# One-core fusion kernel: the second half's keys computed between the gather's products, constant products taken away, attention sums in another order

## The chip, the cores and the metric

The kernel runs on one core of one Trainium2 chip. The metric is the device time of one execution in microseconds, as the median of several. The program is written engine by engine: PE (TensorE), ACT (ScalarE), DVE (VectorE), POOL (GpSimd) and SP, which issues most of the DMAs, each have a list of instructions in a fixed order, and wait for each other by semaphores only.

## What is computed

The reference runs three layers on eight images of 64 tokens (one image is one attention window) and eight texts of 32 tokens, 192 features each. Cut to what matters here:

```
# token layer
x = layernorm(patches @ patch_w + b) * g + b + pe
identity = x
x = gelu(x @ ff1 + b) @ ff2 + b
q, k, v = x @ qkv_w + qkv_b                       # 12 heads of 16
x = softmax(q k^T * 16**-0.5) v @ proj_w + proj_b + identity
x = gelu(x @ ff1 + b) @ ff2 + b + x
h = concat(x, txt)                                # 8 images x 96 tokens
# attention layer: 10 selected tokens per image alone need a result
xn = layernorm(h)
q, k, v = xn @ Wqkv + b
p = softmax((xn @ sel_w + sel_b) / temperature)[..., 1]
idx = top_k(p over the sequence of 96 tokens, 10)
y = xn ; y[idx] += (causal_attention(q, k, v)[idx] @ out_w + out_b) * p[idx]
h = h + y
# expert layer: a shared expert and 16 routed ones, 4 chosen per token
h = h + experts(layernorm(h))
```

## The kernel before

The work runs in stages, most of them in two halves of four images, so that one half's products stand beside the other's copies. Most products are done with operands split in a high and a low part, five products for one; the helpers `w_still` (L545 to L549) and `x_still` (L572 to L576) do that. The order on each engine is written out by hand.

PE's list also holds *constant products*: `keep_busy(site, out)` (L582) multiplies a constant tile `filler` into a bank that nobody reads, as many times as the table `FILL` says for that site. They compute nothing of the result.

**Window attention.** There are six blocks of probabilities, numbered 0 to 5: three for each half. For each, DVE takes the maximum, PE adds it (`take_maxima`, L673), ACT does exp (`window_exp`, L1203), DVE sums and inverts (`window_norm`, L1574 and L1576), POOL multiplies (L491), PE turns the block (`turn_prob`, L682), ACT copies it to `probT` (`prob_out`, L1208), PE multiplies it by the values (`window_values`, L692), and ACT copies the result (`head_rows`, L1218 and L1222). Then PE projects the half (`project`, L703 to L705), DVE adds the residual (L1582), and PE turns x (`turn_x`, L604 and L605). `values(1)` on DVE (L1559, four additions) writes the values of the second half, which `window_values(3)` to `(5)` read. `take_maxima` and the blocks' banks are shared, so a block is turned in the bank in which its scores stood.

**The picks and the gather.** In the attention layer PE computes the selection logits, `qv` (queries and values of a token, `token_rows`, L572 to L576, one image at a time, copied by ACT, L1306) and the keys (`keys(hf)`, L545 to L549; chunk 0 is copied to `akT` by ACT, `keys_chunk0`, L1291; chunk 1 comes with the logits). From the probabilities `psel` DVE finds the ten largest of each image (L1744 to L1757, `pickT`), PE turns that (L876), DVE copies it (`pick`), PE ranks it with a triangular product (L880), and DVE makes the one-hot tile `hot` (L1767). Behind the rank product stand two products of `avb_all` and `out_w` (L888, the value bias through the output weights; each is two records in the trace) and two that write the query bias (L891). The gather then picks the queries: for both chunks of 96 features and all eight images one product of `qv` and `hot` (L899, 10 columns, two records each), with a constant product ahead of every odd image. After it come the turning of `hotp` (L904), eight products with the causal mask into banks 0 and 4 (L914), and the scores (L924). The causal ones wait for `ak_even` (ACT's two key copies), since the keys of the second half stand in bank 4. DVE spreads the gathered queries to `aq_blk` (L1778) ahead of the scores.

ACT does, after `hot`: `hot_heads` (L1339), the weight splits of experts 0 and 1 (`first_split`, L1302) and the down weights (L1345), and then waits for the scores' maxima. POOL subtracts after each split (L531), and SP then loads experts 2 and 3 into the place.

The expert stage from some 116 us to the end is a loop of products that fills PE.

Of the kernel before, what the change touches and what calls it, by code (L numbers as in the profile page):

```python
# [28 lines left out]
DIM, HEADS, HEAD = 192, 12, 16  # L29
# [8 lines left out]
T2, H2N = IMAGES * TOK, HALF_IMG * TOK  # L38
# [3 lines left out]
CH = 96  # L42
CHH = CH // HEAD
SLOTS = IMAGES * PICKED
# [9 lines left out]
AQKV = 3 * DIM + 2  # L54
# [32 lines left out]
def build(nc, d):  # L87
    with ExitStack() as ctx:
# [451 lines left out]
        def _(pe):  # L540
# [37 lines left out]
            def keep_busy(site, out):  # L578


                for k in range(FILL[site]):
                    mm(out[:, :], filler[:, 0:128], filler[:, :], start=True, stop=True)  # L582
# [94 lines left out]
            def turn_prob(i):  # L677

                hf, j = i // 3, i % 3
                pe.wait_ge(s["s_norm"], i + 1)  # L680
                for b in range(HALF_IMG):
                    last = tr(bank[4 * hf + j][:, 128 * b:128 * b + 128],  # L682
                              prob[:, hf, j, 128 * b:128 * b + 128], c("ident"))
                last.then_inc(s["pT_ps"], 1)

            def window_values(i):

                hf, j = i // 3, i % 3
                pe.wait_ge(s["pT_done"], i + 1)
                pe.wait_ge(s["v_done"], 4 * hf + 4)  # L690
                for b in range(HALF_IMG):
                    last = mm(bank[4 * hf + j][0:64, 128 * b:128 * b + 128],  # L692
                              v_blk[:, HALF_IMG * hf + b, j, :], probT[:, hf, j, 128 * b:128 * b + 128],
                              start=True, stop=True)
                last.then_inc(s["o_ps"], 1)
# [85 lines left out]
            turn_prob(3)  # L781
            window_values(2)
            window_values(3)
            keep_busy("prob4", bank[3])
            turn_prob(4)
            pe.wait_ge(d_proj, 16)
            project(0)
            turn_prob(5)
# [54 lines left out]

            ff_out2(1, 0)
# [28 lines left out]
            keys(1)  # L873
            keep_busy("pickT", bank[3])
            pe.wait_ge(s["pickT_done"], 1)
# [8 lines left out]
            pe.wait_ge(s["av_done"], 8)  # L884
            pe.wait_ge(d_aq, 16)
            pe.wait_ge(s["avb_done"], 2)
            for ch in range(2):
                mm(bank[7][0:SLOTS, 0:DIM], avb_all[:, ch, :], out_w[:, ch, :], start=(ch == 0), stop=False,  # L888
                   skip_group_check=True)
# [4 lines left out]
            for ch in range(2):  # L894
                for b in range(IMAGES):
                    if b % 2:
                        keep_busy("gather", bank[2])
                    at = PICKED * b
                    last = mm(bank[(3, 6)[ch]][0:CH, at:at + PICKED], qv[:, b, CH * ch:CH * ch + CH], hot[:, b, :],  # L899
                              start=False, stop=True, skip_group_check=True)  # L900
                last.then_inc(s["aq_ps"], 1)
# [258 lines left out]
        def _(act):  # L1160
# [113 lines left out]
            prob_out(3)  # L1274
            head_rows(2)
            load_table(ACT.Gelu_apprx_tanh, 2)
            head_rows(3)
            prob_out(4)
# [56 lines left out]
            keys_chunk0(1)  # L1335
# [6 lines left out]
            first_split(0)  # L1342
            first_split(1)
# [127 lines left out]
        def _(dve):  # L1471
# [167 lines left out]
            values(1)  # L1639
            window_norm(4)  # L1640
            window_norm(5)
            residual(0)
# [479 lines left out]
```

## Time and profile before

| | |
|---|---|
| median of three runs | 218.96 us (218.49 to 219.30) |
| the profiled execution | 218.63 us |
| its span, first to last instruction | 216.8 us |
| PE busy | 207.6 us (96%), 1425 records |
| DVE, ACT, POOL busy | 147.5, 117.0, 36.5 us |
| granted TensorE clock, mean | 0.999 |

All numbers below are microseconds from the start of the span of the profiled execution, unless marked otherwise. A row of a timeline is a run of equal instructions; its length goes from the first start to the last end, and an end of a product lies about 0.17 after the moment at which the next may start, so that starts are what to subtract. In square brackets stands how long the engine was idle before, and what released it.

### The profile page before, as it was taken

The page shows a single profiled execution, that of the slowest core. Times are in us where ns is not written, and L with a number is a line of the kernel's source. Part 1 is how long each engine was busy: PE and PEld are TensorE (multiplying, and loading weights), DVE is VectorE, ACT ScalarE, POOL GpSimd, SP SyncE. Part 2 cuts the span into 40 slices and gives each one's busy share as a digit, 9 for nine tenths or more (in the row PEclk, how much of TensorE's full clock was granted, in tenths as well). Part 3 has the DMA queues.
Part 4 walks back from the last instruction along what each step waited for, and adds up shares of the span by engine and source line. Part 5 has one row for each costly group of instructions (what it writes and reads, how often), then busy time and mean ns, then how long its engine had stood idle before and what let it go on. Part 6 is the DMA issues. An engine that isn't in the chain of part 4 may idle for free.

```text
span 216.8 us, 4296 instructions
## 1 busy us (share of the span) xinstructions
PE 207.6 (96%) x1425; PEld 190.6 (88%) x1431; DVE 147.5 (68%) x413; ACT 117.0 (54%) x246; POOL 36.5 (17%) x63
## 2 busy tenths in 40 slices
PE   7999999999999999999999999999999999999993
PEld 3988999888899978786887998999999999999992
DVE  0288967873566464545385799787777777777773
ACT  2157934668643856615335657365655555555552
POOL 8011006553761036040040000000000000000000
PEclk9999999999999999999999999999999999999999
DMA  6998000000000000030000001556444444454303
GB/s 216 403 413 249 0 2 5 0 3 0 3 0 0 0 5 0 2 100 0 0 3 0 0 18 32 186 153 185 145 148 140 140 139 142 139 139 139 91 0 109
DMA packets 10081, 18.69 MB, mean 86 GB/s; under 512 B 1425, under 2 KB 4641, under 8 KB 10066
## 3 DMA queue, kind: packets, MB, share of 16 engines
q1 hardware_dynamic: 9344, 16.76, 25.0%
q10 hardware_dynamic: 722, 1.74, 2.1%
q8 instruction: 9, 0.15, 0.3%
q14 instruction: 6, 0.05, 0.1%
HBM read 17.85 MB, written 0.64 MB: 85 GB/s over the span
## 4 chain that ended last, share of the span: by engine, by line
PE 82%; DVE 11%; ACT 2%; issue 2%; POOL 1%; DVEq 0%; POOLq 0%
PE bank L545 7%; PE bank L546 7%; PE bank L548 6%; PE bank L547 6%; PE bank L549 6%; PE bank L582 4%; PE bank L713 4%; PE bank L1044 3%; PE bank L1054 3%; PE bank L1050 3%; PE bank L1045 3%; PE bank L1046 3%; PE bank L692 2%; PE bank L663 2%; PE bank L593 2%
## 5 line engine op out<-in xcount | busy, mean ns | idle before, releaser
L1412 ACT ACTIVATE hid_s<-hid 128x384 fp32r<-128x384 f32 x34 | 17.9, 525 | 25.4 <-DVE hid L1883 25.1
L1402 ACT ACTIVATE silu<-bank,expert_raw 128x384 f32<-128x384 f32 x34 | 19.7, 579 | 10.4 <-PE bank L549 10.4
L1865 DVE SCALAR_TENSOR_TENSOR gated<-bank,expert_raw,silu 128x384 f32<-128x384 f32 x32 | 19.6, 614 | 7.6 <-PE bank L549 7.3
L1889 DVE TENSOR_TENSOR hid_s<-hid,hid_s 128x384 fp32r<-128x384 f32 x34 | 18.6, 552 | 7.8 <-ACT hid_s L1412 7.7
L545 PE MATMUL bank<-tA,ug_w 128*128 128x384 f32 x68 | 23.1, 340 | 0.1
L546 PE MATMUL bank<-tA,ug_w 128*128 128x384 f32 x68 | 22.9, 337 | 0.0
L548 PE MATMUL bank<-tB,ug_w 128*128 128x384 f32 x68 | 22.9, 337 | 0.0
L547 PE MATMUL bank<-tA,ug_w 128*128 128x384 f32 x68 | 22.9, 336 | 0.0
L549 PE MATMUL bank<-tB,ug_w 128*128 128x384 f32 x68 | 22.9, 336 | 0.0
L1883 DVE TENSOR_TENSOR hid<-w_all,gated 128x384 f32<-128x384 f32 x28 | 15.5, 552 | 0.1
L1175 ACT ACTIVATE act<-bank,cols 128x256 f32<-128x256 f32 x24 | 11.1, 472 | 8.0 <-PE bank L567 4.4
L545 PEld LDWEIGHTS bank<-tA,ug_w 128*128 128x128 f32 x68 | 12.8, 188 | 1.1 <-DVE hid L1865 0.4
L548 PEld LDWEIGHTS bank<-tB,ug_w 128*128 128x128 f32 x68 | 12.8, 188 | 0.0
L549 PEld LDWEIGHTS bank<-tB,ug_w 128*128 128x128 f32 x68 | 12.8, 188 | 0.0
L546 PEld LDWEIGHTS bank<-tA,ug_w 128*128 128x128 f32 x68 | 12.8, 188 | 0.0
L547 PEld LDWEIGHTS bank<-tA,ug_w 128*128 128x128 f32 x68 | 12.8, 188 | 0.0
L582 PE MATMUL bank<-filler 128*128 128x512 bf16 x28 | 10.7, 451 | 1.5 <-DVE filler L1474 1.5
L1044 PE MATMUL bank<-hid_s,dn_w 128*128 128x384 f32 x32 | 10.9, 340 | 0.5 <-issue 0.5
L1050 PE MATMUL bank<-hid_s,dn_w 128*128 128x384 f32 x33 | 11.0, 338 | 0.0
L1855 DVE TENSOR_TENSOR ug_w<-expert_raw,ug_w 128x512 fp32r<-128x512 f32 x15 | 10.2, 683 | 1.0 <-ACT ug_w L1394 0.9
L1045 PE MATMUL bank<-hid_s,dn_w 128*128 128x384 f32 x32 | 10.9, 340 | 0.0
L1046 PE MATMUL bank<-hid_s,dn_w 128*128 128x384 f32 x32 | 10.8, 338 | 0.0
(356 smaller groups left out, 546.0 us busy)
## 6 DMA issues: line engine op xcount, KB each, us to landing
w_all<-routing_weights SPq DMA_DIRECT2D x14, 384.0 KB, 3.7
expert_raw<-in_experts SPq DMA_DIRECT2D x17, 256.0 KB, 3.7
expert_raw<-in_experts SPq DMA_DIRECT2D x17, 97.0 KB, 2.0
patches<-in_patches SPq DMA_DIRECT2D x3, 384.0 KB, 7.6
ff_raw<-in_ff ACTq DMA_DIRECT2D x1, 768.0 KB, 7.4
kv_raw<-in_kv SPq DMA_DIRECT2D x1, 578.0 KB, 11.7
patch_w<-in_patch_w ACTq DMA_DIRECT2D x2, 288.0 KB, 4.1
ff_raw<-in_ff SPq DMA_DIRECT2D x1, 576.0 KB, 8.6
```

What stands on the lines that cost most here:

```text
L545: mm(out, wA, aA, start=start, stop=False)
L546: mm(out, wAl, aA, start=False, stop=False)
L547: mm(out, wA, aAl, start=False, stop=False)
L548: mm(out, wBl, aBh, start=False, stop=False)
L549: return mm(out, wB, aB, start=False, stop=True)
L582: mm(out[:, :], filler[:, 0:128], filler[:, :], start=True, stop=True)
L1044: mm(sumA[part], dn_w[p][:, DOWN_HI["A"]], hi, **kw)
L1050: mm(sumB[part], dn_w[p][:, B_BOTH], hid_s[p][:, 0, H2N * part:H2N * part + H2N], **kw)
L1402: a(silu[hf][:, :], bank[3 + 2 * hf][:, 0:H2N], ACT.Silu, bias=expert_raw[:, p, BU:BU + 1]).then_inc(s[f"silu{hf}"], 1)
L1412: a(hid_s[p][:, 0, H2N * hf:H2N * hf + H2N], hid[hf][:, :], ACT.Copy)\
L1865: v.scalar_tensor_tensor((hid if first else gated)[hf][:, :], bank[4 + 2 * hf][:, 0:H2N], expert_raw[:, p, BG:BG + 1], silu[hf][:, :], ALU ...
L1889: v.tensor_tensor(hid_s[p][:, 1, tok], hid[hf][:, :], f(hid_s[p][:, 0, tok]), ALU.subtract)\
```

## The change

Three things are changed, and none of what is computed.

1. Window attention. DVE does `values(1)` after the sums of blocks 4 and 5 and not before them. PE turns block 4 directly after block 3 and ahead of `window_values(2)`, and block 5 ahead of `project(0)` instead of behind it. ACT's copy of block 4 stands ahead of `head_rows(2)`. The constant products at `prob3` and `prob4` are gone.
2. Picks. The two `avb_all` products stand ahead of the turning of the picks, with their waits (for the last `qv` copy among them). Two constant products stand at `hot` instead, behind the rank product.
3. Gather. `keys(1)` is gone from its place behind `token_rows(7)`. Its five products stand one each ahead of images 1, 3, 5, 7 of chunk 0 and image 1 of chunk 1, and the eight constant products there are gone. ACT's copy of these keys moves behind `first_split(0)`.

```diff
 FILL = {
-    ... "prob3": 1, ... "prob4": 1, ... "hot": 0, ...
+    ... "prob3": 0, ... "prob4": 0, ... "hot": 2, ...
@@ PE, window attention
             turn_prob(3)
+            turn_prob(4)
             window_values(2)
             window_values(3)
-            keep_busy("prob4", bank[3])
-            turn_prob(4)
+            turn_prob(5)
             pe.wait_ge(d_proj, 16)
             project(0)
-            turn_prob(5)
             window_values(4)
@@ PE, picks and gather
+            def late_keys(k):
+
+                tok = slice(H2N, T2)
+                w, x = ((kv_w[:, 0, 0:CH], tA[:, 0, tok]), (kv_w[:, 1, 0:CH], tA[:, 0, tok]),
+                        (kv_w[:, 0, 0:CH], tA[:, 1, tok]), (kv_w[:, 1, AQKV:AQKV + CH], tB[:, tok]),
+                        (kv_w[:, 0, AQKV:AQKV + CH], tB[:, tok]))[k]
+                return mm(bank[4][0:CH, 0:H2N], w, x, start=(k == 0), stop=(k == 4), skip_group_check=True)
             token_rows(7)
-            keys(1)
             keep_busy("pickT", bank[3])
+            pe.wait_ge(s["av_done"], 8)
+            pe.wait_ge(d_aq, 16)
+            pe.wait_ge(s["avb_done"], 2)
+            for ch in range(2):
+                mm(bank[7][0:SLOTS, 0:DIM], avb_all[:, ch, :], out_w[:, ch, :], start=(ch == 0), stop=False,
+                   skip_group_check=True)
             pe.wait_ge(s["pickT_done"], 1)
...
             keep_busy("hot", bank[5])
-            pe.wait_ge(s["av_done"], 8)
-            pe.wait_ge(d_aq, 16)
-            pe.wait_ge(s["avb_done"], 2)
-            for ch in range(2):
-                mm(bank[7][0:SLOTS, 0:DIM], avb_all[:, ch, :], out_w[:, ch, :], start=(ch == 0), stop=False,
-                   skip_group_check=True)
...
                 for b in range(IMAGES):
-                    if b % 2:
-                        keep_busy("gather", bank[2])
+                    if b % 2 and ch == 0:
+                        late_keys(b // 2)
+                    elif b == 1:
+                        late_keys(4).then_inc(s["ak_ps"], 1)
@@ ACT
             prob_out(3)
+            prob_out(4)
             head_rows(2)
             load_table(ACT.Gelu_apprx_tanh, 2)
             head_rows(3)
-            prob_out(4)
             prob_out(5)
...
             values_out(7)
-            keys_chunk0(1)
             act.wait_ge(s["hot_done"], 1)
...
             first_split(0)
+            keys_chunk0(1)
             first_split(1)
@@ DVE
             window_norm(3)
-            values(1)
             window_norm(4)
             window_norm(5)
+            values(1)
             residual(0)
```

On PE in window attention, `L682` being the turnings (four products a block), `L692` the values, `L703` the start of project:

```order
 L692 MATMUL bank<-probT,v_blk 64x128 x4
-L682 MATMUL bank<-const,prob 128x128 x4
-L582 MATMUL bank<-filler 128x512
-L682 MATMUL bank<-const,prob 128x128 x4
+L682 MATMUL bank<-const,prob 128x128 x12
 L692 MATMUL bank<-probT,v_blk 64x128 x8
-L582 MATMUL bank<-filler 128x512
 L682 MATMUL bank<-const,prob 128x128 x4
 L703 MATMUL bank<-proj_w,o 128x192
```

Blocks 2, 3 and 4 are now turned in a row (twelve products), and the block that is turned ahead of project is number 5 instead of 4.

On PE from the wait for the picks into the gather, before (`L549` the last of `keys(1)`, `L876` the turning of the picks, `L880` the rank product):

```order
L549 MATMUL bank<-tB,kv_w 96x384
L582 MATMUL bank<-filler 128x512
L876 MATMUL bank<-const,pickT 96x8
L582 MATMUL bank<-filler 128x512
L880 MATMUL bank<-pick,const 96x8
L888 MATMUL bank<-out_w,avb_all 80x192 x2
L891 MATMUL bank<-ones,rows 96x80 x2
L899 MATMUL bank<-hot,qv 96x10
L582 MATMUL bank<-filler 128x512
L899 MATMUL bank<-hot,qv 96x10 x2
```

and now (`L576` the last of `token_rows(7)`, `L885` the `avb_all` products, `L888` the turning, `L892` the rank product, `L849` a product of `late_keys`):

```order
L576 MATMUL bank<-kv_w,tB 96x384
L582 MATMUL bank<-filler 128x512
L885 MATMUL bank<-out_w,avb_all 80x192 x2
L888 MATMUL bank<-const,pickT 96x8
L582 MATMUL bank<-filler 128x512
L892 MATMUL bank<-pick,const 96x8
L582 MATMUL bank<-filler 128x512 x2
L897 MATMUL bank<-ones,rows 96x80 x2
L907 MATMUL bank<-hot,qv 96x10
L849 MATMUL bank<-tA,kv_w 96x384
L907 MATMUL bank<-hot,qv 96x10 x2
```

The keys left the place behind `token_rows(7)`, the `avb_all` products moved ahead of the turning, and a key product stands where the first constant one of the gather stood.

The end of the gather on PE now, from the fourth key product on (before, a constant product stood ahead of every odd image to the end):

```order
L849 MATMUL bank<-tB,kv_w 96x384
L907 MATMUL bank<-hot,qv 96x10 x2
L849 MATMUL bank<-tB,kv_w 96x384
L907 MATMUL bank<-hot,qv 96x10 x7
L912 MATMUL bank<-const,hotp 80x96
L922 MATMUL bank<-causal_r,hot_heads 124x96 x8
```

The last seven gather products have nothing between them.

## Rows read from the trace of the kernel before

**Rows 1.** The page: busy time of PE, and the chain by engine.
```profile
PE 207.6 (96%) x1425; PEld 190.6 (88%) x1431; DVE 147.5 (68%) x413; ACT 117.0 (54%) x246; POOL 36.5 (17%) x63
...
PE 82%; DVE 11%; ACT 2%; issue 2%; POOL 1%; DVEq 0%; POOLq 0%
```

**Rows 2.** The chain in order of time: start us, us, what.
```profile
1.46 3.56 PE bank L582 x8
...
47.08 0.60 ACT prob L1203
...
49.27 0.60 ACT probT L1208
```

**Rows 3.** Timeline of PE, window attention: start, us, instruction, idle before.
```profile
49.92 1.96 PE L692 MATMUL bank<-probT,v_blk 128*64 128x128 f32 x16 [0.41 <-ACT probT L1208]
51.81 0.39 PE L582 MATMUL bank<-filler 128*128 128x512 bf16 x1
52.04 0.60 PE L682 MATMUL bank<-const,prob 128*128 128x128 f32 x4
52.48 0.49 PE L703 MATMUL bank<-proj_w,o 128*128 128x192 f32 x2
...
54.43 0.60 PE L682 MATMUL bank<-const,prob 128*128 128x128 f32 x4
54.96 1.09 PE L692 MATMUL bank<-probT,v_blk 128*64 128x128 f32 x8
55.98 0.33 PE L604 MATMUL bank<-const,x 128*128 128x128 f32 x1
```

**Rows 4.** Timelines of DVE, POOL and ACT, window attention.
```profile
47.38 1.46 DVE L1559 TENSOR_TENSOR v_blk<-bank,rows 64x192 f32<-64x192 f32 x4
48.88 0.69 DVE L1574 TENSOR_REDUCE ssum<-prob 128x8 f32<-128x512 f32 x1
...
47.54 1.04 POOL L491 TENSOR_TENSOR prob<-prob,srec 128x512 f32<-128x512 f32 x1 [2.50 <-DVE srec L1576]
49.88 2.04 POOL L491 TENSOR_TENSOR prob<-prob,srec 128x512 f32<-128x512 f32 x2 [1.29 <-DVE srec L1576]
...
51.04 0.78 ACT L1222 ACTIVATE o<-bank 64x256 f32<-64x256 f32 x2 [0.69 <-PE bank L692]
```

**Rows 5.** The chain in order of time, picks and gather.
```profile
89.82 0.71 PE bank L888 x4
...
91.29 0.23 PE bank L582
...
91.78 0.23 PE bank L582
```

**Rows 6.** Timelines of PE and ACT, picks and gather.
```profile
87.65 0.33 PE L545 MATMUL bank<-tA,kv_w 128*96 128x384 f32 x1
87.83 0.33 PE L546 MATMUL bank<-tA,kv_w 128*96 128x384 f32 x1
87.85 0.49 ACT L1306 ACTIVATE qv<-bank 96x384 f32<-96x384 f32 x1 [0.48 <-PE bank L576]
...
89.02 0.21 PE L876 MATMUL bank<-const,pickT 8*96 8x8 f32 x1 [0.33 <-DVE pickT L1757]
...
89.67 0.86 PE L888 MATMUL bank<-out_w,avb_all 96*80 96x192 f32 x4
...
90.46 0.56 PE L891 MATMUL bank<-ones,rows 1*96 1x80 f32 x4
...
90.95 0.34 PE L899 MATMUL bank<-hot,qv 96*96 96x10 f32 x2
```

**Rows 7.** Weight loads of the bias rows, timeline; the weighted values in the chain.
```profile
90.46 0.41 PEld L891 LDWEIGHTS bank<-ones,rows 1*96 1x96 f32 x4 [0.27 <-issue]
...
104.07 1.57 PE bank L946 x16
```

**Rows 8.** Timeline of ACT behind the weight splits.
```profile
98.43 0.34 ACT L1351 ACTIVATE aprob<-bank,amax 124x96 f32<-124x96 f32 x1 [5.72 <-DVE amax L1792]
```

**Rows 9.** Windows: busy us by engine (instructions), PEclk, DMA share, GB/s.
```profile
48.20:51.60 3.40, 2.99 (x25) 2.67 (x25) 2.26 (x6) 2.64 (x6) 2.10 (x3) 1.00 0.00 0
91.00:95.00 4.00, 3.93 (x42) 3.56 (x42) 0.74 (x2) 1.71 (x4) 2.31 (x2) 1.00 0.17 39
95.00:99.40 4.40, 4.40 (x48) 2.83 (x47) 2.41 (x5) 0.97 (x7) 0.00 (x0) 1.00 0.31 88
```

6 rows, old and new, of the table FILL are left out of this document.

## The prediction

> **What bounds the kernel now.** I read the page first: PE is busy 207.6 of 216.8 us, and the chain that ended last is 82% PE and 11% DVE [rows 1]. So a product taken from PE counts where no other engine is waited for, and a step of DVE counts in the few places where PE stands. Then I followed the chain of waits through the two stretches that the change touches, and there the timelines of PE, ACT, DVE and POOL.
>
> In window attention the chain runs through exp, a head copy and the third `probT` copy of ACT [rows 2], and from 49.92 on through PE alone. PE stands idle for 0.41 us ahead of the products of `window_values(2)`, for that copy [rows 3]. POOL divides the block of probabilities of number 3 (counted from 0) from 47.54, and numbers 4 and 5 from 49.88 on. Number 4 is late because DVE sums it only after the four additions of `values(1)`: they take 47.38 to 48.84, though exp of that block ended at 47.68 [rows 2, 4].
>
> In the pick stretch the chain is DVE's while it finds the ten largest per image, and from 89.02 on PE's: small products, two `avb_all` products (0.71 in the chain), bias rows, and then pairs of gather products with a constant one between them, 0.50 us a period [rows 5]. While DVE picks, PE computes the keys of the second half (five products from 87.65) and then stands for 0.33 us [rows 6].
>
> **The window attention.** Before, from 49.92 on, PE's starts give: 16 records of values 1.89, the constant 0.23, turning 0.44, project 1.95, turning 0.53, values 1.02, and x is turned at 55.98 [rows 3]. (The 0.09 that a block of 64-column products costs at each change of shape is in these figures.) The other constant stands between two turnings ahead of the 0.41 of idle time, so it was free.
>
> After, DVE sums block 4 as soon as exp is done: 47.7 plus 0.69, 0.20 and hops of some 0.03 gives 48.6. POOL is free at 48.58 and divides it from 48.7 to 49.75 (1.04 each), number 5 until 50.8. `turn_prob(4)` then starts at 49.85. It is ahead of `window_values(2)`, whose copy is there at 49.87, so PE now waits for POOL instead of ACT, and the start of the chain moves only 0.07. From there: turning 0.53 with the shape change, values 1.89, turning 0.44, project 1.95, change 0.09, values 1.02. That puts the turning of x at 55.77, 0.2 us earlier: the second constant and 0.07, less one change of shape.
>
> What must not be late: `window_values(3)` needs `values(1)`, which DVE now does from 49.6 to 51.1; PE asks for it at about 51.25, a cover of only 0.15. `project(0)` needs the copy of head block 2; its products end at 51.4, two copies of 0.78 put it at 52.3, and PE comes to project at 52.7. The residual needs 0.56 on DVE after project and has a value block of 1.0 beside it. The `probT` copy of block 4 (0.6) moves ahead of the head copy on ACT, into the 0.69 in which ACT was idle [rows 4]. Bounds of this part: 0 (each new cover fails a little) and 0.45 (both constants count). I take 0.2. From there to the picks the chain is PE's products and the few DVE and POOL steps that wait for them (82% and 12% of it in all [rows 1]), so I pass it on whole.
>
> **The pick stretch.** The bias products wait for the last `qv` copy, which ends at 87.85 + 0.49 = 88.34 [rows 6]. PE sees that at 88.40, and the block of two takes 0.79 from its start to the start of what follows (89.67 to 90.46). So the turning of the picks, ready at 89.02, starts at 89.19: 0.17 late, on the path. I keep 0 to 0.3 for it. The rest of the pick chain is as long as before, and `hot` is there at about 90.5. PE comes there later: 89.65, 0.19 for the rank product, 0.46 for two constants, 0.09 change of shape and 0.49 for the bias rows give the first gather product at 90.85, against 90.95. That is 0.1 gained of the 0.79 moved; the two new constants and the late start take the rest.
>
> **The gather.** Eight periods of 0.50 take 4.0 us from 90.95 on [rows 5, 6]. What is a pair worth without its constant? It is four records, and no row shows four without a large product before them. The four loads of the bias row, also 96 columns wide, take 0.41, of which the last is 0.16: a step of 0.083, so a pair of 0.33 to 0.34 [rows 7]. The records of the later weighted values, with 60 columns instead of 10, come every 1.57/16 = 0.098, a pair of 0.39 [rows 7]; that is the upper end. A constant thus costs 0.16 in a pair, less than its 0.23, since the next load hides behind it. A key product streams for 0.175 (steps of the rows from 87.65), 0.05 less than the constant, so I take 0.105 for one; its bounds are 0 and 0.175. After: 8 x 0.34 + 5 x 0.105 = 3.25, against 4.0: a gain of 0.75. With the ends it is 8 x 0.39 + 5 x 0.175 = 4.0 (gain 0) and 8 x 0.33 + 0 = 2.65 (gain 1.35). The gather moves whole on the path, since DVE spreads the queries only when it ends.
>
> Behind it, the wait for the key copy is new. The fifth key product is at about 92.9; ACT, free from about 92 after its first weight split, copies from there for 0.58 to 93.85 (the PE row's own end, 0.33 after its start, comes first). PE asks at 94.1, so 0.25 covers it. The second split, and with it POOL's second subtraction and the load of expert 3, goes later by some 2.0 us; ACT had nothing to do for 5.72 us there [rows 8]. `aq_blk` is done 0.65 after the gather, beside the 0.96 of the causal products, as before.
>
> **The sum.** 0.2 + 0.1 + 0.75 = 1.05 us. The profiled execution took 218.63 (span 216.8 and 1.8 around it), so 217.6 for one like it. The median of the runs is 218.96, 0.33 higher; on that scale I predict 217.9. A measurement of this kernel tells 0.5%, 1.1 us, from no change: under 217.87 is faster, over 220.05 slower. The forecast lies on that line.
>
> **Rivals.** *The clock falls.* The granted clock reads 1.00 in all stretches shown [rows 9]. The change takes ten constant products away and adds two. What replaces them in the second half of the gather are 10-column products, four records in 0.34 us with hardly a column streaming, followed by eight causal ones; nowhere before do so many small products stand without a large one for 2 us at such a low stream. If the clock goes from 2.4 to 1.2 GHz there, the score products and start of the residual behind it, 95 to 99.4, in which PE is busy for 4.40 of 4.40 us [rows 9], would take up to twice as long. The first eight constants show that pace: 3.56 us, 0.445 each against 0.23 [rows 2, 5]. Half of that stretch slow costs 2.2, all of it 4.4; net of the gain, 217.9 + 2.2 = 220.1 to 222. It decides when the slow spell holds more than about 1 us of streams. For it: before, 91 to 95 and 95 to 99.4 had PE busy for 3.93 of 4.00 and 4.40 of 4.40 us [rows 9], and the first of them loses nearly half of its streams. Against it: in the idle 0.41 before 49.92 and 0.33 before 89.02 PE does nothing at all and the clock holds [rows 3, 6, 9]. Chance 0.16.
>
> The Trainium skill ("TensorE: Matmul & The Clock Gate", Part 1) says that "the default state is throttled, and activity releases the throttle". By that rule work without results can be worth its time, and taking it away would lead to the 220.1 and more of this rival instead of the 217.9. The trace agrees with it in its first products alone, which run at half pace; it has no spell of little work long enough to show the clock fall.
>
> *A new wait takes the place.* The key copy or `values(1)` comes last: covers of 0.25 and 0.15. A key product that costs 0.175 each, the bare pair at 0.39, or the picks late by 0.3 belong here too. Then the gain is 0.3 to 0.7 and the time 218.3 to 218.6. For it: every cover is thin. Against it: they shift with the work that they cover. Chance 0.27.
>
> *The small products run better than thought,* with the pair at 0.33, keys nearly free behind loads, and both constants of the attention counted: 1.3 to 1.7, 217.3 to 217.6. Chance 0.17.
>
> *The forecast,* 217.6 to 218.2: chance 0.40.
>
> **Chances and range.** Faster by over 0.5%: all of the third rival and 0.26 of the forecast's 0.40, and none else: 0.43. Slower: 0.12 of the clock rival, and 0.02 for what I don't see: 0.14. Same: 0.43. The likeliest case alone is 217.5 to 218.3; for 8 in 10 the range reaches up into the clock's and down into the third: 217.2 to 219.9.
>
> **What would show it.** In the changed profile: PE standing for POOL's `prob` before turning block 4, until about 49.85, and x turned near 55.8; the picks turned at 0.15 after DVE is done with them; the first gather product 0.3 (0.2 + 0.1) earlier in the span; 3.2 to 3.3 us from it to the turning of `hotp`, with bare pairs every 0.34; no wait for `akT` ahead of the causal products; PEclk at 1.00 throughout; and the rest of the span, from the first score product to the end, as long as before. A granted clock under 1.00 near 94 to 99, a wait for ACT ahead of the causal products, or a pair step near 0.4 would make it wrong.

## The result, and the profile after

The changed kernel takes 223.78 us, the median of 10 runs (222.50 to 229.88), against 219.16 for the kernel before, also of 10 runs (218.49 to 219.64). It is slower: the ratio is 1.0197, with a 95% interval of 1.0175 to 1.0219, so that it is slower is clear, and whether by as much as 2% is not. The three runs of the changed kernel over 228 us are left out of that ratio. They belong to this story all the same, since in all of its runs the clock fell and only the length of the slow spell differs. The profiled execution took 223.69 us, its span is 221.9.

The page, first the busy times, then the busy tenths of PE and the granted clock in 40 slices of 5.5 us:

```profile
PE 212.0 (96%) x1417; PEld 194.1 (87%) x1423; DVE 147.7 (67%) x413; ACT 117.0 (53%) x246; POOL 36.6 (16%) x63
...
PE   7999999999999998999999999999999999999993
...
PEclk9999999999999999955899999999999999999998
```

PE has eight instructions fewer than in [rows 1] and is busy 4.4 us longer. In the clock's row, three slices ahead of the last are not at 9: they are the eighteenth to the twentieth, from about 94 to 111 us. In PE's own row nothing shows there. Windows of the same kernel place it (length, PE, weight loads, DVE, ACT, POOL, clock, DMA share, GB/s):

```profile
92.00:94.00 2.00, 2.00 (x22) 1.96 (x20) 0.65 (x1) 0.56 (x2) 1.27 (x1) 0.93 0.00 0
94.00:96.00 2.00, 2.00 (x14) 2.00 (x14) 0.44 (x1) 1.01 (x3) 1.09 (x1) 0.50 0.50 139
96.00:102.00 6.00, 5.53 (x38) 3.65 (x38) 1.97 (x5) 1.12 (x7) 0.00 (x0) 0.50 0.14 44
102.00:108.00 6.00, 6.00 (x29) 4.92 (x29) 2.60 (x7) 1.89 (x7) 0.00 (x0) 0.55 0.00 0
```

The granted clock is 1.00 (2.4 GHz) to about 93.7 and 0.50 (1.2 GHz) from there on. The 0.93 of the first row means 0.14 x 2.00 = 0.28 us at half clock before 94.0. In the last row 0.45 x 2 x 6.00 = 5.4 us are at half clock, so the spell ends near 107.4. It lasts 13.7 us. It begins in a stretch in which PE is recorded as busy for all of its time.

PE's timeline from the picks to the end of the spell (start, length, instruction, idle before):

```profile
88.49 0.88 PE L885 MATMUL bank<-out_w,avb_all 96*80 96x192 f32 x4 [0.58 <-ACT qv L1314]
89.30 0.21 PE L888 MATMUL bank<-const,pickT 8*96 8x8 f32 x1
...
90.97 0.34 PE L907 MATMUL bank<-hot,qv 96*96 96x10 f32 x2
91.16 0.40 PE L849 MATMUL bank<-tA,kv_w 128*96 128x384 f32 x1
...
91.67 0.39 PE L849 MATMUL bank<-tA,kv_w 128*96 128x384 f32 x1
...
93.23 0.39 PE L849 MATMUL bank<-tB,kv_w 128*96 128x384 f32 x1
93.46 2.06 PE L907 MATMUL bank<-hot,qv 96*96 96x10 f32 x14
95.37 0.36 PE L912 MATMUL bank<-const,hotp 96*80 96x96 f32 x1
95.44 1.87 PE L922 MATMUL bank<-causal_r,hot_heads 96*124 96x96 f32 x8
97.23 0.58 PE L932 MATMUL bank<-akT,aq_blk 96*60 96x96 f32 x4
...
102.92 2.24 PE L938 MATMUL bank<-hx,const 96*96 96x192 f32 x6
104.95 1.03 PE L945 MATMUL bank<-const,aprob 124*96 124x124 f32 x4
...
107.06 0.97 PE L954 MATMUL bank<-aprobT,qv 96*96 96x60 f32 x8
107.86 0.59 PE L945 MATMUL bank<-const,aprob 124*96 124x124 f32 x4
```

The bare pairs (the 14 records from 93.46) take (95.37 - 93.46)/14 = 0.136 us a record on average. The clock was lost 0.26 us after they began, so the first few still ran at full clock, and the last ten take (95.37 - 93.77)/10 = 0.16 each:

```profile
93.77 1.75 PE L907 MATMUL bank<-hot,qv 96*96 96x10 f32 x10
```

The same places in the timeline of the kernel before, with the last row ahead of its window attention that both share:

```profile
46.55 0.70 PE L673 MATMUL bank<-smax,ident_r 128*128 128x512 f32 x2
...
94.96 0.26 PE L904 MATMUL bank<-const,hotp 96*80 96x96 f32 x1
...
95.97 0.38 PE L924 MATMUL bank<-akT,aq_blk 96*60 96x96 f32 x4
...
99.32 1.22 PE L930 MATMUL bank<-hx,const 96*96 96x192 f32 x6
100.73 0.63 PE L937 MATMUL bank<-const,aprob 124*96 124x124 f32 x4 [0.19 <-DVE aprob L1807]
...
102.12 0.86 PE L946 MATMUL bank<-aprobT,qv 96*96 96x60 f32 x8
102.81 0.59 PE L937 MATMUL bank<-const,aprob 124*96 124x124 f32 x4
```

And the rows of window attention of the changed kernel, of PE and of POOL:

```profile
46.81 0.70 PE L673 MATMUL bank<-smax,ident_r 128*128 128x512 f32 x2
...
50.06 0.66 PE L682 MATMUL bank<-const,prob 128*128 128x128 f32 x4 [0.51 <-POOL prob L491]
...
56.09 0.33 PE L604 MATMUL bank<-const,x 128*128 128x128 f32 x1
...
47.80 3.21 POOL L491 TENSOR_TENSOR prob<-prob,srec 128x512 f32<-128x512 f32 x3 [2.50 <-DVE srec L1584]
```

Starts subtracted from starts, the two executions compare as follows.

| stretch of PE | before | after | difference |
|---|---|---|---|
| span's start to the shared row L673 | 46.55 | 46.81 | +0.26 |
| to the first turning of x | 9.43 | 9.28 | -0.15 |
| to the first gather product | 34.97 | 34.88 | -0.09 |
| gather, to the turning of `hotp` | 4.01 | 4.40 | +0.39 |
| causal products, to the first score product | 1.01 | 1.86 | +0.85 |
| scores, to the start of the residual | 3.35 | 5.69 | +2.34 |
| to the first turning of `aprob` | 1.41 | 2.03 | +0.62 |
| to the first weighted values | 1.39 | 2.11 | +0.72 |
| to the second turning of `aprob` | 0.69 | 0.80 | +0.11 |
| sum | | | +5.05 |

That is the whole difference of the two profiled executions (223.69 - 218.63 = 5.06). The first line lies ahead of the change and varies from run to run. Everything lost lies inside the slow spell. At half clock the small products take twice as long (0.16 against the 0.081 that the bare records took at full clock, below); the stretches of the table grow by less than that.

### The profile page after: what moved, and what is told of

Its sections match the earlier page's. It is cut to its first block, busy times and chain, and to the rows that moved or that the text cites. A ratio compares the mean times of both kernels' runs of the same rounds, so it can differ in the third digit from the quotient of the medians.

```text
span 221.9 us, 4280 instructions
## 1 busy us (share of the span) xinstructions
PE 212.0 (96%) x1417; PEld 194.1 (87%) x1423; DVE 147.7 (67%) x413; ACT 117.0 (53%) x246; POOL 36.6 (16%) x63
## 4 chain that ended last, share of the span: by engine, by line
PE 81%; DVE 9%; DMA 2%; issue 2%; POOL 2%; ACT 2%; ACTq 1%; DVEq 0%; POOLq 0%
PE bank L545 7%; PE bank L546 6%; PE bank L548 6%; PE bank L547 6%; PE bank L549 6%; PE bank L713 4%; PE bank L1052 3%; PE bank L1062 3%; PE bank L1058 3%; PE bank L1053 3%; PE bank L1054 3%; DMA rows<-in_rows 2%; PE bank L692 2%; PE bank L938 2%; PE bank L663 2%
## 5 line engine op out<-in xcount | busy, mean ns | idle before, releaser
L549 PE MATMUL bank<-tB,ug_w 128*128 128x384 f32 x68 | 22.9, 336 | 0.0
L549 PEld LDWEIGHTS bank<-tB,ug_w 128*128 128x128 f32 x68 | 12.8, 188 | 0.0
L1402 ACT ACTIVATE ug_w<-expert_raw 128x512 fp32r<-128x512 f32 x15 | 9.3, 622 | 1.0 <-DMA expert_raw<-in_experts 0.6
```

Source lines behind the costliest of these rows:

```text
L549: return mm(out, wB, aB, start=False, stop=True)
```

## The experiments

"Held" means that the granted clock of an execution is at least 0.996; in the others it reads 0.984 or less, with a slow spell. It lasts some 7 us in the profiled execution of e5 and 27 in that of e6; the clock of 0.933 in four other executions of e6 means 2 x 0.067 x 230.5 = 31 us, an estimate. Which of the two an execution does is settled by chance in some kernels, so the share of runs that held is a result beside the time. The kernel before fell in one of 68 runs beside the experiments (226.38 us) and in none of the 10 beside the result. In the kernels that both hold and fall, the ratio compares the runs that held.

### Which of the parts loses the clock

**e1: the attention edit alone, on the kernel before.**

```diff
-    ... "prob3": 1, ... "prob4": 1, ...
+    ... "prob3": 0, ... "prob4": 0, ...
@@ PE, ACT and DVE of window attention as in the change; all behind it as before
```

> The edit in window attention alone (order of the sums, of the turnings and of the probT copy, two constant products gone), the picks and the gather as before. Theory 1 (the clock falls because of the picks and the gather): granted clock 1.00 throughout, and 0.15 us faster than before, as the turning of x came 0.15 earlier in the changed kernel once its later start of 0.26 is taken off. Theory 2 (each stretch that lost constant products costs the clock a part): the granted clock falls here too, some us slower.

Measured: 218.92 us (218.55 to 219.26, 10 runs, all held), ratio 0.9989 [0.9979, 0.9999]. The attention edit gains 0.24 us (0.02 to 0.46 by the interval), and alone it does not make the clock fall.

**e2: the edits of picks and gather alone, with the attention of before.**

```diff
-    ... "prob3": 0, ... "prob4": 0, ...
+    ... "prob3": 1, ... "prob4": 1, ...
@@ PE, ACT and DVE of window attention as before; picks and gather as in the change
```

> The edits in the picks and the gather alone, window attention as before. Theory 1: the clock falls as in the changed kernel, 4.6 to 5.0 us slower than before. Theory 2: it falls for a shorter time, 2 to 3 us slower.

Measured: 223.95, 222.86, 230.15 and 229.10 us. All four fell. The loss is in picks and gather.

**e3: the changed kernel with the constant products ahead of images 3, 5 and 7 of chunk 1 put back,** so that no pairs are bare.

```diff
                     elif b == 1:
                         late_keys(4).then_inc(s["ak_ps"], 1)
+                    elif b % 2:
+                        keep_busy("gather", bank[2])
```

> The changed kernel with the constant products put back ahead of images 3, 5 and 7 of the gather's second chunk, so that no pair stands bare. Theory 1a (what comes before the bare pairs lets the clock fall: in the changed kernel it fell 0.26 us after the last key product): it still falls near 93.7, 4.5 to 5.5 us slower than before. Rival 1b (the bare pairs are the cause, as the prediction had it): the clock stays at 1.00 and the kernel takes 218.9 to 219.2, 0.2 us less than before at most.

Measured: five of ten runs held, at 218.95 to 219.41, ratio 0.9996 [0.9982, 1.0009]; the others took 224.12, 224.26, 230.38, 230.40 and 230.42. So the bare pairs are not needed for the fall, but they make it surer. Neither expectation fits: the first had the clock fall always, the second never. The profiled execution held. Its gather, by PE's timeline:

```profile
91.16 0.34 PE L909 MATMUL bank<-hot,qv 96*96 96x10 f32 x2
91.35 0.40 PE L849 MATMUL bank<-tA,kv_w 128*96 128x384 f32 x1
...
91.87 0.40 PE L849 MATMUL bank<-tA,kv_w 128*96 128x384 f32 x1
...
93.94 0.38 PE L582 MATMUL bank<-filler 128*128 128x512 bf16 x1
...
94.44 0.38 PE L582 MATMUL bank<-filler 128*128 128x512 bf16 x1
...
95.27 0.26 PE L914 MATMUL bank<-const,hotp 96*80 96x96 f32 x1
```

A period with a key product is 0.52 us, one with a constant product 0.50. The gather takes 4.11, more than the 4.01 of before. With the clock held, five key products in the place of five constants gain nothing.

**e4: the changed kernel with three constant products instead of one in the wait for the last `qv` copy.**

```diff
-    ... "pickT": 1, ...
+    ... "pickT": 3, ...
```

> The changed kernel with three constant products instead of one in the wait for the picks, where PE was idle for 0.58 us; by their streams of 0.22 they end as the last qv copy does, so they cost nothing on the path. Theory 1a: with more work ahead of the gather the clock holds, or falls later and for a shorter time; if it holds, 218.4 to 218.7 (0.5 to 0.7 under before). Rival 1b: nothing changes in the bare pairs, so it falls as in the changed kernel, 223.8.

Measured: 224.04, 226.88, 228.29 and 228.80 us, all four fell (ratio 1.0404 [1.0361, 1.0448]). Work in the wait does not save the changed kernel.

**e5: the bare pairs alone.** On the kernel before, the constants ahead of images 3, 5 and 7 of chunk 1 are left out.

```diff
-                    if b % 2:
+                    if b % 2 and not (ch == 1 and b > 1):
                         keep_busy("gather", bank[2])
```

> The kernel before without the constant products ahead of images 3, 5 and 7 of the gather's second chunk, and nothing else changed. With those three back in the changed kernel its profiled run held the clock, though other runs of it took 224 and 230 us. Theory 3 (the bare pairs are a sufficient cause): the clock falls in most runs, 4 to 5 us slower; in a run in which it holds, the bare pairs come every 0.34 and it takes 218.7. Theory 4 (the whole stretch from the picks to the end of the gather adds up, and the bare pairs alone are not enough): the clock holds in most runs, 218.7, 0.4 to 0.5 us under before.

Measured: 220.62, 222.75, 227.06 and 228.60 us. All four fell: leaving out three constant products, 0.22 us each, is enough to lose the clock. Theory 3 came true, and theory 4 in this form missed. The profiled execution is the shortest of them, and its clock fell late, near 96.9, over two us behind the end of the bare pairs. PE's timeline, and the windows around the fall:

```profile
93.41 1.28 PE L899 MATMUL bank<-hot,qv 96*96 96x10 f32 x14
94.54 0.26 PE L904 MATMUL bank<-const,hotp 96*80 96x96 f32 x1
...
93.00:95.00 2.00, 2.00 (x25) 1.95 (x24) 0.93 (x2) 0.00 (x0) 1.40 (x2) 1.00 0.28 40
95.00:97.00 2.00, 2.00 (x21) 1.25 (x20) 1.57 (x4) 0.00 (x0) 0.00 (x0) 0.98 0.75 219
97.00:101.00 4.00, 4.00 (x25) 2.37 (x25) 1.19 (x3) 1.43 (x9) 0.00 (x0) 0.50 0.02 6
```

Here the bare pairs ran at full clock: 1.13/14 = 0.081 a record, 0.325 a pair. The prediction had 0.33 to 0.34. The gather takes 94.54 - 91.01 = 3.53, 0.48 less than before. The pairs themselves are as cheap as was thought, and what follows them is not.

**e6: the key products in the gather alone.** All three constants of e3 are there, the bias products are where they were before, and nothing takes the keys' place in the wait for the picks.

```diff
@@ on the kernel before
-            keys(1)
@@ gather
-                    if b % 2:
+                    if b % 2 and ch == 0:
+                        late_keys(b // 2)
+                    elif b == 1:
+                        late_keys(4).then_inc(s["ak_ps"], 1)
+                    elif b % 2:
                         keep_busy("gather", bank[2])
@@ ACT: keys_chunk0(1) behind first_split(0)
```

> The keys of the second half in the gather in place of five of its constant products, the other three kept, the bias products and the attention as before, no constant products at hot. Theory 4 (it adds up; here the bias products stand right ahead of the gather as before): the clock holds in most runs. Time with the clock held: the keys stood in a wait before, and a period with a key took 0.52 against 0.50 with a constant, so 0.1 slower than before, 219.1 to 219.4. Rival (what matters is that PE is idle over 1 us in the wait for the picks): the clock falls.

Measured: 232.35 us (230.64 to 232.66, 5 runs), ratio 1.0605 [1.0587, 1.0622]. All fell, for at least as long as in any other kernel. Theory 4 had the clock hold in most runs and missed; its rival, PE idle in the wait, forecast the fall. PE's timeline and windows:

```profile
89.23 0.21 PE L883 MATMUL bank<-const,pickT 8*96 8x8 f32 x1 [0.97 <-DVE pickT L1768]
...
93.00:95.00 2.00, 2.00 (x14) 1.80 (x13) 0.65 (x1) 0.79 (x2) 0.51 (x1) 0.57 0.24 28
...
113.00:121.00 8.00, 8.00 (x31) 6.31 (x31) 1.49 (x6) 0.53 (x2) 0.00 (x0) 0.53 0.00 0
```

PE stands for 0.97 us in front of the picks, in the place that the keys had filled, and the clock falls near 93.3 (0.43 x 2 x 2.00 = 1.7 us of the first window are slow) and is back near 120.5 (0.47 x 2 x 8.00 = 7.5 us of the last). Against e3, of which half the runs held, it has the two bias products behind the wait and not in it, no constants at `hot`, and the attention of before, which e1 clears. So the bias products in the wait, the two constants at `hot`, or both together lessen the harm; which of them was not tested apart.

**e7: the bias products ahead of the picks, and two constants at `hot`, on the kernel before.**

```diff
             keep_busy("pickT", bank[3])
+            (the waits and the two avb_all products)
             pe.wait_ge(s["pickT_done"], 1)
@@ and "hot": 2 in their old place
```

> The bias products ahead of the turning of the picks and two constant products at hot, with the keys of the second half left ahead of them, and gather and attention as before. The keys end at 88.5 in the numbers of the profile before, a constant and the two bias products take the next 1.0, so the picks are turned near 89.55 instead of 89.02. Theory: 0.3 us slower than before with the clock held (0.53 late, 0.79 out of the path, 0.46 of constants and 0.09 into it); this edit alone gains only where the keys leave the wait. Rival: the bias products are worth their 0.79 less 0.46 of constants, 0.3 us faster.

Measured: 219.31 us (218.90 to 219.76, 10 runs, all held), ratio 1.0007 [0.9997, 1.0018], so +0.15 us, not clear of nothing, where 0.3 was expected. PE's timeline:

```profile
89.29 0.82 PE L879 MATMUL bank<-out_w,avb_all 96*80 96x192 f32 x4
90.04 0.21 PE L882 MATMUL bank<-const,pickT 8*96 8x8 f32 x1
```

With the keys still in the wait there is no room left for the pair of products, and the picks are turned late. It is harmless to the clock.

### Can the gain be had without the fall

**e8: the attention edit, and one bias product each in the place of the constants at `pickT` and `pick`.** The gather, with its eight constants, is as before, and no constants stand at `hot`.

```diff
-            keep_busy("pickT", bank[3])
+            (the waits) (product 0 of avb_all)
             pe.wait_ge(s["pickT_done"], 1)
...
-            keep_busy("pick", bank[3])
+            (product 1 of avb_all)
```

> The attention edit on the kernel before, and the two bias products one each in the places of the constant products of the two waits (for the turning of the picks and for their copy), whole gather with its constants as before. Theory: the attention edit gives 0.24 as measured; the first bias product of 0.33 ends at 88.95 in the numbers before, just ahead of 89.02, the second may be 0.1 late, and 0.7 leaves the path: 0.24 + 0.6 = 0.8 under before, 218.3 to 218.5, and the clock holds, since each stretch keeps its streams. Rival: the clock falls in some runs, as the waits lose their constant products.

Measured: 218.17, 218.47, 223.52 and 224.69 us; two of four held. With two constants fewer the clock falls in some runs, as the rival had it, though the gather is untouched.

**e9: the attention edit, and one bias product in the place of the constant at `pickT`,** the other where it was.

```diff
-            keep_busy("pickT", bank[3])
+            (the waits) (product 0 of avb_all)
```

> The attention edit, and the first bias product alone in the place of the constant product ahead of the turning of the picks; the second where it was, ahead of the gather. With both in the waits the kernel took 218.2 and 218.5 with the clock held, and 223.5 and 224.7 in two other runs. Theory 4 (the streams between the picks and the gather's end add up, and what is taken from there costs margin): it holds in all or nearly all runs, since one product of 0.33 less leaves the stretch, and takes 0.24 + 0.33 = 0.57 less than before, 218.5 to 218.7. Rival (any constant product of the waits is needed): it falls in some runs too.

Measured: ten of twelve runs held, 218.21 to 219.12, ratio 0.9978 [0.9964, 0.9992]; the other two took 230.23 and 230.38. The gain of 0.48 by that ratio is near the 0.57 expected.

**e10: e8 with one constant product behind the rank product.**

```diff
-    ... "hot": 0, ...
+    ... "hot": 1, ...
```

> The attention edit and both bias products in the waits, with one constant product at hot, right ahead of the bias rows. Theory 4: it holds in more runs than without that constant (2 of 4), and takes 0.22 more than 218.3, so 218.5 to 218.7. Rival: what was lost in the waits themselves is the cause, and one constant behind them changes nothing: it falls in half of the runs.

Measured: 218.43 us (218.20 to 218.77, 6 runs, all held), ratio 0.9958 [0.9944, 0.9971].

**e11: e3 with the three constants of e4 in the wait.**

```diff
-    ... "pickT": 1, ...
+    ... "pickT": 3, ...
+                    elif b % 2:
+                        keep_busy("gather", bank[2])
```

> The changed kernel with the constant products ahead of images 3, 5 and 7 of the second chunk (5 of 10 runs held the clock with these) and three instead of one in the wait for the picks (alone they changed nothing). Theory 4 (it adds up): the clock holds in clearly more than half of the runs, and the held time is 218.9 to 219.1, the same as before: what the change has left when the clock holds is the attention's 0.24 less some 0.1 to 0.2. Rival (the wait has no part in it): half of the runs fall again.

Measured: seven of eleven runs held, ratio of those 0.9996 [0.9983, 1.0009]; the others took 224.44, 224.60, 224.86 and 230.90. Beside e3's five of ten this tells nothing: whether filling that wait helps is open.

**e12: the changed kernel with all eight constants of the gather kept beside the five key products.**

```diff
                     elif b == 1:
                         late_keys(4).then_inc(s["ak_ps"], 1)
+                    if b % 2:
+                        keep_busy("gather", bank[2])
```

> The changed kernel with all eight constant products of the gather kept, ahead of every odd image of both chunks, beside the five key products. Against the kernel with three of them kept (4.11 us of gather, clock held in 5 of 10 runs) this adds five constants at 0.16 to 0.23 us. Theory (what is taken away between the picks and the end of the gather adds up, and large products put back give the clock its margin again): the clock holds in at least 9 of 10 runs, the gather takes 4.9 to 5.3 us, and the time is 219.8 to 220.2, 0.3 to 0.5% over the kernel before. Rival (the constants of the gather have little to do with it; the float32 key products in the place of the constants, or the picks stretch ahead of them, decide): it falls in about half of its runs, as with three of them, and those are at 225 and more. Second rival (a constant beside a key product is free, since loads and streams overlap): 219.0 with the clock held.

Measured: 220.23 us (219.72 to 220.64, 7 runs, all held), ratio 1.0051 [1.0035, 1.0066]. PE's timeline:

```profile
91.08 0.34 PE L909 MATMUL bank<-hot,qv 96*96 96x10 f32 x2
91.27 0.40 PE L849 MATMUL bank<-tA,kv_w 128*96 128x384 f32 x1
...
92.02 0.40 PE L849 MATMUL bank<-tA,kv_w 128*96 128x384 f32 x1
...
96.33 0.26 PE L914 MATMUL bank<-const,hotp 96*80 96x96 f32 x1
```

The clock holds in all runs, as the first theory said. This kernel is the changed one in everything but those constants, so it is their absence that loses the clock in it. A period is 0.75 here and 0.50 with the constant alone: a key product costs 0.25, all of its place in the row and more than the 0.175 that it takes among its like [rows 6]. The gather takes 96.33 - 91.08 = 5.25.

**e13: e10 again.**

```diff
@@ nothing differs from e10
```

> The same kernel as the one with the value bias products in the two waits and one constant product behind the rank product, timed again, since six runs that all held are few beside a kernel like it that fell in two of four. If its margin is real: all or all but one of its runs hold, at 218.2 to 218.8, ratio to before 0.994 to 0.998. If the six were luck: two or more of ten or so fall, to 223 and more, and the ratio of the others is the same.

Measured: 218.28 us (218.01 to 218.51, 6 runs, all held), ratio 0.9961 [0.9946, 0.9977]. With e10 that is twelve of twelve, so this version is faster than the kernel before by some 0.9 us (0.4%) and than the changed one by some 5.4. PE's timeline:

```profile
56.00 0.33 PE L604 MATMUL bank<-const,x 128*128 128x128 f32 x1
...
88.54 0.49 PE L876 MATMUL bank<-out_w,avb_all 96*80 96x192 f32 x2
89.04 0.21 PE L879 MATMUL bank<-const,pickT 8*96 8x8 f32 x1
89.18 0.55 PE L881 MATMUL bank<-out_w,avb_all 96*80 96x192 f32 x2
...
90.00 0.56 PE L889 MATMUL bank<-ones,rows 1*96 1x80 f32 x4 [0.16 <-issue]
90.49 0.34 PE L897 MATMUL bank<-hot,qv 96*96 96x10 f32 x2
```

From the turning of x to the first gather product it takes 34.49 us, against 34.97 before. The 0.48 come from two bias products that stand where two constants stood, one of them in the wait for DVE's copy of the picks (the constant product at `hot` has no record in this trace; its place shows as the 0.16 of idle time ahead of the bias rows). With the 0.24 of e1 this is most of the gain.

## Why the prediction was wrong

The prediction gave 217.9 us and a range to 219.9, and the kernel took 223.78. The step that failed is that the clock holds: the forecast had "PEclk at 1.00 throughout" and all behind the gather as long as before, and the runs showed a granted clock of 0.50 for 13.7 us, which cost 5.4. That fall was the first rival. It was seen, with its cause and nearly its place, and then weighed wrongly, in its chance and in its price. A second step, the cost of a key product, was mis-sized too, and is answered below.

- **Its chance, 0.16.** The argument against it was that PE stood idle for 0.41 and 0.33 us elsewhere and the clock held. That compared the wrong thing. The runs show that no wait is needed for the fall: e5 has none that the kernel before lacks, and falls in four of four. Nor does the busy share in the trace tell: it is 2.00 of 2.00 us in the window in which the clock falls. What counted, as far as the runs tell, was what the whole stretch from behind the last `token_rows` product to the end of the gather holds of large products, the wait for the picks included. Three constants fewer in its last part (e5), five fewer and two more at `hot` (e3, half of the runs), or two fewer in its first part (e8, two of four) are each enough to lose it at times, and all put back hold it (e12, seven of seven). The table below sorts all kernels so. The kernel before stood close to the edge itself (one fall in 68 runs), and nothing in its one trace told that. The remark that the 91 to 95 window "loses nearly half of its streams" was the right one to build on.
- **Its price, 2.2 to 4.4.** It took the slow stretch to end at 99.4, where the small products end. It lasted to 107.4, and 7 to 31 us in the experiments. With the clock held the gather would have taken 3.62 (to 93.46 as it did, then 14 records at the 0.081 of e5). So the fall cost 4.40 - 3.62 = 0.78 in it and the 0.85, 2.34, 0.62, 0.72 and 0.11 of the table behind it, 5.4 us in all. That the small products double at half clock was right.
- **Its place.** "95 to 99.4" began too late; the fall came at 93.7, within the bare pairs themselves, after the key products had already run. e6 falls earlier still, with the constants kept behind its keys.

All kernels have the five key products and the two bias products somewhere in that stretch. By the number of constant products beside them, the runs are:

| constant products in the stretch | runs that held |
|---|---|
| 4 | changed kernel 0 of 10, e2 0 of 4 |
| 5 | e6 0 of 5 |
| 6 | e4 0 of 4 |
| 7 | e3 5 of 10, e5 0 of 4 |
| 8 | e8 2 of 4 |
| 9 | e9 10 of 12, e10 with e13 12 of 12, e11 7 of 11 |
| 10 | kernel before 77 of 78, e1 10 of 10 |
| 12 | e7 10 of 10, e12 7 of 7 |

The share rises with the number. It was sorted so after the runs, and it is no full account: kernels with the same number differ (7 and 9), which so few runs do not settle, and in e6 the longer wait may have its own part.

The Trainium skill ("TensorE: Matmul & The Clock Gate", Part 1) says that a hardware block sets the ratio of clock pulses by how busy PE has been recently. The runs agree that recent work decides, and add what "busy" is not: the engine's recorded busy time, which was full when the clock fell.

The other steps, in their order:

- **Window attention, 0.2 us: right in its wait, 0.15 by the trace.** PE waits for POOL's block, as it was put (0.51 <-POOL at 50.06, where ACT's copy was waited for in [rows 3]). POOL runs its three blocks in a row. x is turned 0.15 earlier, since the turnings of blocks 4 and 5 took 0.59 and 0.49 where the sum had 0.53 and 0.44; e1 gives 0.24 by time, with an interval that holds both.
- **The pick stretch, 0.1: right in size.** The terms of the prediction add up to 90.88 and not 90.85, so to 0.07. The first gather product comes 0.09 earlier after the turning of x. The block of bias products starts at 88.49, for the `qv` copy, and ends as the turning starts at 89.30.
- **The bare pair, 0.34: right,** 0.325 in e5.
- **The key product, 0.105: wrong.** Its period is 0.52, which is 0.195 over the bare pair, and 0.25 beside a constant (e12), beyond the upper bound of 0.175. The reasoning that the next load hides behind it took the 0.175 of a row of its like. Why it costs more among other products was not found. With it, at full clock, the gather would have gained 4.01 - 3.62 = 0.39 and not 0.75, and the sum would have been 0.15 + 0.09 + 0.39 = 0.6 and not 1.05, some 218.3 us: the outcome of the second rival, and under the 1.1 us that the prediction took for its measure of a difference.
- **The key copy: right, though the late clock covers it.** Its row in ACT's timeline, 0.58 from 93.66, ends at 94.24, over a microsecond ahead of the causal products at 95.44, where PE has no idle time.

```profile
93.66 0.58 ACT L1299 ACTIVATE akT<-bank,cols 96x384 f32<-96x384 f32 x1 [1.44 <-PE bank L849]
```

- **The rest as before: wrong,** as the table shows, up to 107.86 and as before behind it.

Still open: what exactly of the work in the picks and the gather lets the clock fall. That the constant products of the gather count is shown by e5 and e12; that all large products of the stretch count alike is not, and the chance by which the same kernel falls in one run and not in the next is not explained.

## What to carry to other kernels

Before constant products are taken out, or large products are moved out of a wait, look at the stretch as a whole: if what remains is a chain of products with few columns, price the rival "the clock falls" at a slow spell of 7 to 31 us, which cost from some 2 us (the shortest run of e5, 220.62 against 219.16 less its gain of 0.48) to 13 (e6), and not at the length of the small products. A product with a result can take the place of one without, in the same wait (e10); the margin that is left then has to be measured, so run a version that takes such work away many times: a kernel that is faster in two of four runs (e8) is not yet faster.

## What the runs showed of the hardware that was not expected

- The granted clock went from 1.00 to 0.50 while PE was recorded busy for 2.00 of 2.00 us, in 10-column products with full weight loads (1.96 of 2.00 us). PE's last idle time ahead of it, 0.58 us, had ended at 88.49.
- Falling is a matter of chance for the same program: five of ten runs in e3, seven of eleven held in e11, two of four in e8. The length of the spell varies too: in e3 the runs that fell took 5 us more or 11 us more, with nothing between.
- The granted clock came back during products of the same kind as those that ran slow, at 107.4 in the changed kernel, and only at 120.5 in e6.
- The view of the granted clock does not show everything: it reads 1.00 from 1.40 to 5.00 us in the kernel before, where eight constant products take 0.445 us each, against 0.23 later [rows 2, 5].
- A constant product of 0.22 to 0.23 us in a chain of small ones costs 0.17 (0.50 a period against 0.325), and a float32 key product of 384 columns 0.195 to 0.25, though five of them in a row take 0.175 each [rows 6].
